# Down parts one chunk later on TensorE, the result behind the third silu product on VectorE

## What was changed

On TensorE, each down part moves behind the gate and up chunk that follows it: parts 0 and 1 of tile u-2 come after chunks 2 and 3 of step u, and parts 2 and 3 come after chunks 0 and 1 of the next step. On VectorE, `hidden_q` comes right after the second product of a step, then the third product, then `result` (before: second product, `result`, `hidden_q`, third product).

```diff
@@ tensor engine
             def step(u, par):
-                if live(u):
-                    gate_up(u, par, 0)
-                if live(u - 3):
-                    down(u - 3, 1 - par, NC - 1)
+                for c in range(2):
+                    if live(u):
+                        gate_up(u, par, c)
+                    if live(u - 3):
+                        down(u - 3, 1 - par, c + 2)
                 if u == NT + 1:
                     for c in range(NC):
                         last_transposes(c)
-                for c in range(1, NC):
+                for c in range(2, NC):
                     if live(u):
                         gate_up(u, par, c)
                     if live(u - 2):
-                        down(u - 2, par, c - 1)
+                        down(u - 2, par, c - 2)
@@ vector engine
                 if live(u):
                     hidden(u, par, 1)
+                if live(u - 1) and not last(u - 1) and u not in CHAIN_FIRST:
+                    hidden_q(u - 1, 1 - par)
+                if live(u):
+                    hidden(u, par, 2)
                 if live(u - 3):
                     result(u - 3, 1 - par)
                 if live(u - 1) and last(u - 1):
                     last_out(1)
                     last_out(3)
-                elif live(u - 1) and u not in CHAIN_FIRST:
-                    hidden_q(u - 1, 1 - par)
-                if live(u):
-                    hidden(u, par, 2)
                 if live(u + 2):
                     tile_max(u + 2, par)
```

## The program it belongs to

```python
def bit_linear(x, w):
    qx = activation_quant(x)      # per row: round(x * 127 / max|x|), scaled back
    qw = weight_quant(w)          # ternary
    return qx @ qw.T

h = silu(bit_linear(x, w_gate)) * bit_linear(x, w_up)   # 2048 wide
h = rms_norm(h, ln_weight)
return bit_linear(h, w_down)                            # 512 wide

x = x + experts(layernorm(x), tokens, ctx)              # first layer
x = x + ffn(layernorm(x), w_gate, w_up, w_down, ln_weight)
```

## The kernel as it stood

| | before |
|---|---|
| median of 3 runs | 323.32 us (322.91 to 324.89) |
| profiled execution | 324.73 us, span 323.0 us, granted clock 0.991 |
| TensorE (PE) busy | 303.4 us, 94% |
| VectorE (DVE) busy | 247.0 us, 76% |
| ScalarE (ACT) busy | 215.1 us, 67% |
| GpSimd (POOL) busy | 230.8 us, 71% |
| `result`, VectorE L1550, one | 0.74 us |
| a down part of consecutive tiles in one place of the step, TensorE L1083 | starts at 241.05 and 251.41 us |
| TensorE's idle time before down parts, ended by the transposed quants | 1.4 us, 2 places |

### One profiled run, no edit

The page is one execution under the profiler, slowest core; times in us unless marked ns, Lnnn a source line. Parts: engine busy times, 40 slices in busy tenths (PEclk is TensorE's granted clock), DMA queues, the critical chain, the costliest instruction groups (busy, mean ns, idle before and its releaser), DMA issues.

```text
span 323.0 us, 5656 instructions
## 1 busy us (share of the span) xinstructions
PE 303.4 (94%) x1505; PEld 151.0 (47%) x1505; DVE 247.0 (76%) x565; ACT 215.1 (67%) x305; POOL 230.8 (71%) x298
## 2 busy tenths in 40 slices
PE   1799999999999998999999999999999999999993
PEld 1555645554555554544443444344444444444441
DVE  5798977657874689638868898989889898986591
ACT  3787578768666754345757877787777867787530
POOL 2354776247587676993479799997999979999554
PEclk9979999999999999999999999999999999999998
DMA  6989689206999396543223433534244433444303
GB/s 205 351 307 374 184 288 383 94 0 155 241 209 244 65 121 183 107 81 68 55 43 67 82 84 80 115 84 89 64 109 98 84 79 84 109 80 105 89 12 131
DMA packets 75615, 43.64 MB, mean 135 GB/s; under 512 B 66048, under 2 KB 66048, under 8 KB 75456
## 3 DMA queue, kind: packets, MB, share of 16 engines
q1 hardware_dynamic: 72784, 34.09, 44.4%
q0 software_dynamic: 2800, 9.18, 8.0%
HBM read 22.81 MB, written 4.19 MB: 84 GB/s over the span
## 4 chain that ended last, share of the span: by engine, by line
PE 35%; DVE 20%; issue 17%; ACT 13%; POOL 8%; DMA 4%; DVEq 1%; POOLq 0%; SPq 0%; ACTq 0%
PE psum L956 25%; ACT STAGE L774 6%; DVE STAGE L1471 5%; POOL STAGE L547 4%; DMA STAGE<-experts_dram 3%; DVE stb L1420 3%; ACT STAGE L757 2%; PE psum L1016 2%; PE psum L938 2%; PE psum L949 2%; DMA CT<-STAGE 2%; ACT w_junk L766 2%; DVE sx L1443 2%; POOL out_dram L574 2%; PE psum L905 1%
## 5 line engine op out<-in xcount | busy, mean ns | idle before, releaser
L1016 PE MATMUL psum<-WT,STAGE 128*128 128x512 bf16 x512 | 120.3, 379 | 0.1
L547 POOL TENSOR_TENSOR STAGE<-STAGE 128x512 f32<-128x512 f32 x64 | 81.4, 1273 | 22.8 <-DVE STAGE L1471 22.0
L1016 PEld LDWEIGHTS psum<-WT,STAGE 128*128 128x128 bf16 x512 | 49.8, 98 | 60.8 <-DMA STAGE<-STAGE 0.6
L1083 PE MATMUL psum<-WT,CT 128*128 128x512 bf16 x256 | 64.6, 379 | 1.4 <-DMA CT<-STAGE 1.4
L1471 DVE SCALAR_TENSOR_TENSOR STAGE<-psum,sx,STAGE 128x512 f32<-128x512 f32 x64 | 47.6, 747 | 9.4 <-ACT STAGE L757 8.4
L956 PE MATMUL psum<-CT,xT 128*128 x228 | 52.5, 379 | 0.9 <-DVE CT L1262 0.6
L956 PE MATMUL psum<-CT,hT 128*128 x228 | 52.3, 379 | 0.6 <-issue 0.6
L757 ACT ACTIVATE STAGE<-psum,sx 128x512 f32<-128x512 f32 x64 | 43.1, 676 | 9.9 <-PE psum L1016 7.1
L774 ACT ACTIVATE STAGE<-STAGE,sh 128x2048 int16<-128x2048 f32 x15 | 30.0, 2002 | 27.7 <-DVE sh L1535 27.7
L1083 PEld LDWEIGHTS psum<-WT,CT 128*128 128x128 bf16 x256 | 24.7, 98 | 32.3 <-DMA CT<-STAGE 3.0
L1478 DVE TENSOR_REDUCE sh<-STAGE 128x1 f32<-128x1024 f32 x31 | 37.4, 1206 | 1.8 <-POOL STAGE L547 1.8
(11 more groups left out here) (164 smaller groups left out, 422.4 us busy)
## 6 DMA issues: line engine op xcount, KB each, us to landing
STAGE<-w_gate_dram SPq DMA_DIRECT2D x8, 512.0 KB, 9.0
STAGE<-w_up_dram SPq DMA_DIRECT2D x8, 512.0 KB, 7.3
STAGE<-w_down_dram SPq DMA_DIRECT2D x8, 512.0 KB, 5.1
STAGE<-experts_dram SPq DMA_DIRECT2D x3, 1024.0 KB, 8.5
STAGE<-experts_dram SPq DMA_DIRECT2D x2, 512.0 KB, 9.7
STAGE<-ln_weight_dram SPq DMA_DIRECT2D x1, 1024.0 KB, 6.0
X<-x_dram,idx POOLq DMA_INDIRECT x16, 6.5
STAGE<-STAGE SPq DMA_TRANSPOSE x16, 2.4
```

The costliest lines, as they stand in the source:

```text
L547: nc.gpsimd.tensor_tensor(hw[par][:, c * D:(c + 1) * D], h[:, c * D:(c + 1) * D], lnw[:, c * D:(c + 1) * D], ALU.mult).then_inc(hw_ok, 1)
L1016: done_by = nc.tensor.matmul(ps[pair(n)].rearrange("p (c i) -> p c i", i=P), qxT[par][:, k, :], block_w[:, k, :, :], start=(k == 0), stop= ...
L1083: done_by = nc.tensor.matmul(d_ps[par].rearrange("p (c i) -> p c i", i=P), qT[par][:, k, :], rows_w[:, k, :, :], start=(k == 0), stop=(k = ...
```

## Forecast, written ahead of the run

A VectorE and ScalarE loop, lengthened from 10.07 to 10.77 to 10.9 us, was taken to outpace TensorE's 10.36 as the limit: 5.3 to 6.8 us more, about 0.5 off for stalls, small TensorE gains; predicted 328.6 us, 325.6 to 331.0.

## Timing with the edit

The edit cost 3.4% of the run time.

| | before | after |
|---|---|---|
| median of 4 runs | 323.72 us (322.91 to 324.89) | 335.13 us (334.33 to 335.72) |
| ratio | | 1.034, 95% interval 1.0315 to 1.0365 |
| profiled execution, span | 323.0 us | 333.1 us |

The kernel became 3.4% slower, 11.4 us. First the page of the profile after: its span, the busy times, and the groups (line, engine, operation, operands, count, busy us, mean ns, then idle us before them and what ended it).

A forecast was written before the change was run, and what follows sets the result against it.

The forecast's parts named there:

- the loop would take the pace from TensorE: Middle tile steps: the VectorE and ScalarE loop, 10.07 us before, becomes longer than TensorE's 10.36 us and sets the pace.
- the old place was free: VectorE before the change: result (0.74 us) runs while VectorE would wait for ScalarE's scaling, with 0.70 us idle even after it.
- the loop would grow to 10.77, perhaps 10.9 us: Full steps: result inside the loop makes 10.07 + 0.70 = 10.77 us, perhaps 10.9 as GpSimd's output scale and third weighting wait.
- 5.3 to 6.8 us more: Casts of step 2 to step 14: the added time forecast over the 123.2 us before.
- the tail hangs on VectorE's last maxima: End of the kernel: it hangs on the last tile's maxima on VectorE, so it passes the steps' delay on.
- TensorE's half has small gains: TensorE: 1.4 us of waits for transposed quants go, last gate and up chunk comes one down part (1.03 us) earlier.
- The 0.5 us taken off for stalls that the new phase avoids: Final deduction from the forecast time: about 0.5 us for stalls that the loop's new phase avoids.
- The 128.5 to 130.0 us: Casts of step 2 to step 14 after: one step of 10.07 us and eleven of 10.77 to 10.9.

## Afterwards

### Why the prediction had the direction right and the size too small

The cause of the slowdown is the new place of VectorE's result operation. Before, it ran while VectorE waited for ScalarE's scaling of the hidden values, which cost nothing; now it stands inside a loop over VectorE, ScalarE and GpSimd that comes round once a tile. The loop's period rose from 10.07 to 11.00 us, over TensorE's 10.36 us a tile. With VectorE's order changed alone and TensorE's left as it was, the kernel took 332.81 us against 323.78 for the kernel before, 9.0 of the 11.4 us; with TensorE's order changed alone it took 322.77 us. The forecast was 328.6 us, 5.3 more than before; the time was 335.13.

- **That the loop would take the pace from TensorE: right.** Every full step after takes 11.00 us, and no silu in them waits for TensorE any more.
- **That the old place was free: right.** With the result operation put in twice in its old place, the steps stayed at 10.07 us; the time rose by 0.7%, most of it after the last step.
- **That the loop would grow to 10.77, perhaps 10.9 us: too small.** The result's own share was right, 0.66 us. The prediction named GpSimd's wait for the result, but not where it comes back. GpSimd overwrites the output scale that the result reads, so it waits for it (1.39 us idle); then come its third weighting and the input scales of the next tile, and ScalarE's first silu needs those. That adds 0.27 us a step. With four places for the output scale, and GpSimd's first weighting held back behind a cast of VectorE that it would else have blocked, the period was 10.74 us and the time 329.11 us. Over the stretch from step 2 to step 14 the prediction had 5.3 to 6.8 us more, and 7.94 us were measured.
- **That the tail hangs on VectorE's last maxima, passes the delay on, and TensorE no longer sets the end: wrong, and the largest miss.** The tail added 3.1 us, where the prediction had nothing. One microsecond lies between the casts of the last two steps: the third weighting again waited for the result (1.31 us), and here VectorE's maximum waits for the fourth right behind it (1.85 us idle against 0.59). In the kernel with four places for the scale and the weighting held back, this step was back at 9.30 us. The other 2.07 us lie on TensorE. The last gate and up chunk waited 4.43 us for a PSUM bank that the late VectorE had not freed. The wait did not make the chunk late against VectorE: it started 1.42 us after the cast of step 15, and 1.41 before. The time was lost behind it: at a granted clock of 0.50 (1.2 GHz) the chunk took 3.60 instead of 1.90 us, and the down matmuls took 6.76 instead of 5.52 us, as there were 28 and not 24 and the clock was still at 0.84 from 315.7 to 319.0 us. So the last tile's transposes waited for TensorE, and started 11.40 us after the cast instead of 9.16. Part of that comes with VectorE's order alone: there the wait was 1.95 us, the chunk took 2.95 us, and the transposes started 10.02 us after the cast. TensorE's new order added the other 1.38 us. With three of the down parts made ahead of the chunk, inside the idle time, the clock there was 1.00, the transposes followed on VectorE again (9.15 us), and the time fell from 335.13 to 332.54 us.
- **That TensorE's half has small gains: right alone, wrong in sign with the other half.** Alone it gained 1.0 us (ratio 0.9969). TensorE's idle time ahead of down parts went from 1.4 us to nothing, as forecast, but ahead of gate and up chunks it rose from 0.1 to 1.5 us; nor is the gain in the tail (20.16 us from the cast of step 15 to the end, 20.20 before). Its steps had one of 11.33 us where the profiled run before had two of 11.23. Where the 1.0 us comes from is not settled beyond that. Beside VectorE's half it cost 335.13 - 332.81 = 2.3 us. In the profiled runs 1.4 us of it lie in the tail (22.27 against 20.9 us), where a down part moved behind the last chunk no longer fills the idle time ahead of it. Where the rest lies is open: those two executions differ by only 1.3 us in all.
- **The 0.5 us taken off for stalls that the new phase avoids: counted twice.** The 128.5 to 130.0 us were steps without a stall, set against 123.2 us that held two, so that gain was inside the 5.3 to 6.8 us. Nor is it a matter of phase. Two steps before took 11.23 us and not 10.07, 2.3 us in all, because the loop of 10.07 us ran 0.29 us a step ahead of TensorE until it was set back: the silu's wait for TensorE grew from 0.17 to 0.95 us over four steps, and those steps took 10.36 us on average, TensorE's pace. In the kernel with the result operation put in twice, the four steps from one long step to the next took 10.36 us each as well. A loop of 11.00 us never catches up with TensorE, and after none did.

### What to carry to other kernels

When an operation moves within an engine's order, ask first whether its old place was idle time, and then follow every loop that closes once a tile, not only the one on that engine: a wait that only protects a reused buffer (here one column of scales) ties another engine to the operation's new place. A loop that is 3% shorter than the busiest engine's period looks harmless and is the next limit. A long step that returns every few tiles may belong to the busiest engine's pace: average over several steps before counting on its going away. And a move that helps an engine while it is the limit can hurt in the drain, where the same engine now has idle time ahead of the moved work and none behind it.

### What the hardware showed beside this

GpSimd can hold up an operation of VectorE until its own operation ends, and how the two stand in time decides it. Before, in two steps, GpSimd's weighting began just as VectorE went on from a cast to a tiny operation with two inputs, and that one took 1.23 us instead of 0.15:

```profile
259.46 0.26 DVE L1461 CAST STAGE<-STAGE 128x512 bf16<-128x512 int16 x1
259.60 1.26 POOL L547 TENSOR_TENSOR STAGE<-STAGE 128x512 f32<-128x512 f32 x1
259.64 1.23 DVE L1523 TENSOR_TENSOR sh<-sh 128x1 f32<-128x1 f32 x1
```

It ended with the weighting (260.87 against 260.86 us). In the kernel with four places for the scale but nothing to keep the engines apart, it was the int16 to bf16 cast that began 0.44 us into the weighting and took 0.96 instead of 0.26 us, in ten steps in a row; that turned a saving of 0.27 us a step into a loss of 0.42 us (11.42 against 11.00 us), and a wait that let the weighting start only after the cast removed it, from 336.42 to 329.11 us. The Trainium skill, "SBUF — State Buffer", section "Who interferes with whom", says that VectorE, in its two-port modes (casts can enter them) or with two inputs in SBUF, and GpSimd share one pair of ports, that whichever starts first has it for its whole instruction, and that the other is blocked and not slowed. These traces agree: both held operations are of those kinds (which mode the cast took is not in the trace), and both ended within 0.15 us of the end of the weighting.

TensorE's clock fell after idle time, but the length of the idle time alone does not tell when. After 4.43 us of idle time the chunk's 8 matmuls took 3.60 us at a granted clock of 0.50 (1.2 GHz); after 1.83 us of idle time, in the kernel with three down parts made earlier, they took 1.90 us at 1.00 (2.4 GHz). With VectorE's order changed alone the idle time was 1.95 us, and the same matmuls took 2.95 us at 0.63, a mean of the two levels. In these last two kernels TensorE had run almost without a gap for 10 us ahead of the idle time. What decided between them is open.
